# A graph attention kernel: slot sums through a same-node matrix on TensorE, block joins moved behind the loop

**Profile.** How to read it: one execution, slowest core, us unless ns; L and a number is a source line. 1 busy time by engine, 2 the same in 40 slices (tenths; PEclk the granted TensorE clock), 3 DMA queues, 4 the chain that set the end, 5 groups by cost and what they waited for, 6 DMA issues and landing times. The chain is left out here.

```text
span 3245.1 us, 42500 instructions
## 1 busy us (share of the span) xinstructions
PE 2513.1 (77%) x9839; PEld 1220.4 (38%) x9917; DVE 2716.2 (84%) x4184; ACT 2095.0 (65%) x6024; POOL 2107.7 (65%) x2036
## 2 busy tenths in 40 slices
PE   1168878888888877778888882699999739999990
PEld 0133333333333333333333332444444324444440
DVE  7279999999999999999999978588888817888883
ACT  0177777777777877777777752366666416666651
POOL 8688888888888888885222215277777247777743
PEclk9579999999999999999999995699999859999995
DMA  2122222222222222222111113344443122333320
GB/s 72 44 60 76 68 76 55 76 73 70 75 68 76 65 65 75 69 71 64 44 43 44 45 36 88 86 101 101 100 101 98 46 65 79 91 91 93 94 69 18
DMA packets 159354, 229.61 MB, mean 71 GB/s; under 512 B 51888, under 2 KB 107517, under 8 KB 159024
## 3 DMA queue, kind: packets, MB, share of 16 engines
q1 hardware_dynamic: 89238, 170.04, 16.5%
q0 software_dynamic: 70032, 58.66, 10.0%
HBM read 161.51 MB, written 66.82 MB: 70 GB/s over the span
## 5 line engine op out<-in xcount | busy, mean ns | idle before, releaser
L632 POOL DMA_INDIRECT record<-in_x,edge_in x758 | 874.6, 1154 | 218.2 <-issue 206.3
L1500 POOL DMA_INDIRECT got<-projected,message_at x720 | 695.1, 965 | 321.1 <-issue 217.6
L784 PE MATMUL bank<-pair,ident 128*128 128x512 f32 x1722 | 844.5, 608 | 0.0
L692 ACT ACTIVATE pair<-bank,runs 128x32 f32<-128x32 f32 x3936 | 726.4, 335 | 71.8 <-PE bank L796 71.8
L1533 PE MATMUL bank<-hot,x_parts 128*128 128x512 bf16 x2730 | 644.1, 380 | 44.8 <-ACT hot L1567 40.0
L865 DVE TENSOR_TENSOR pair<-bank,runs 128x512 f32<-128x512 f32 x738 | 463.9, 683 | 49.0 <-PE bank L804 48.5
L784 PEld LDWEIGHTS bank<-pair,ident 128*128 128x128 f32 x1722 | 328.0, 196 | 259.2 <-issue 251.9
L1533 PEld LDWEIGHTS bank<-hot,x_parts 128*128 128x128 bf16 x2808 | 276.4, 102 | 389.9 <-issue 132.4
L1563 ACT ACTIVATE distance<-layer_facts,minus_line 128x1024 bf16<-128x1024 f16 x312 | 341.0, 1140 | 37.0 <-DMA layer_facts<-fact_table 32.7
L1633 DVE SCALAR_TENSOR_TENSOR typed<-layer_facts,group_no,bank 128x512 f32<-128x512 uint8 x312 | 233.2, 748 | 136.3 <-PE bank L1541 129.0
L731 ACT ACTIVATE pair<-pair 128x1024 f32<-128x1024 f32 x246 | 246.7, 1051 | 110.3 <-DVE pair L922 110.3
(11 more groups left out here) (302 smaller groups left out, 3411.0 us busy)
## 6 DMA issues: line engine op xcount, KB each, us to landing
layer_facts<-fact_table SPq DMA_DIRECT2D x156, 512.0 KB, 3.7
row_sums<-stored SPq DMA_DIRECT2D x123, 256.0 KB, 2.1
records<-record SPq DMA_DIRECT2D x33, 816.0 KB, 4.2
record<-in_x,edge_in POOLq DMA_INDIRECT x806, 2.4
got<-projected,message_at POOLq DMA_INDIRECT x720, 2.5
restart_at<-restart_table SPq DMA_DIRECT2D x123, 64.0 KB, 3.2
edge_in<-in_edges SPq DMA_DIRECT2D x33, 216.0 KB, 2.7
inverse_rows<-inverse_table SPq DMA_DIRECT2D x48, 96.0 KB
```

Source lines behind the costliest of these rows:

```text
L632: pool.indirect_dma_start(m.record[t][:, c, X_AT:X_AT + FEATS], None, d.x, bass.IndirectOffsetOnAxis(m.edge_in[t][:, c, FEATS:FEATS + 1], ...
L692: last = a.activation(pair[u1][:, s, :, f * FEATS:(f + 1) * FEATS], act_ps[:, :].rearrange("p (c n) -> p c n", c=2)[:, :, f * FEATS:(f + 1 ...
L784: last = t.matmul(sums_ps[:, :], first_slot[v][:, :] if s == 0 else m.ident[:, :], pair[v][:, s, :, :].rearrange("p c n -> p (c n)"), star ...
L1500: pool.indirect_dma_start(got[i][:, s, :], None, m.projected[k], bass.IndirectOffsetOnAxis(m.message_at[:, n, s:s + 1], 0)).then_inc(got_i ...
```

**Starting point.**

- median of 3 runs: 3241.52 us (3241.37 to 3242.57)
- the profiled execution's own time: 3246.87 us
- its span: 3245.1 us
- VectorE busy, share of the span: 2716.2 us, 84%
- TensorE busy: 2513.1 us, 77%
- GpSimd busy: 2107.7 us, 65%
- ScalarE busy: 2095.0 us, 65%
- attention loop, by the timeline: about 160 to 1945 us
- 700 to 1100 us alone: VectorE, TensorE, GpSimd, ScalarE busy: 378.5, 325.9, 325.1, 316.1 of 400 us

**Computes.**

```python
w_m = (efeat @ W_msg + b_msg).reshape(E, in_f, -1)
w_a = (efeat @ W_attn + b_attn).reshape(E, in_f, -1)
h_src = feat[src][:, :, None]
e1 = w_m * h_src
e2 = w_a * h_src
seg_max = jax.ops.segment_max(e2, dst, num_segments=N)
ex = jnp.exp(e2 - seg_max[dst])
denom = jax.ops.segment_sum(ex, dst, num_segments=N)
attn = ex / denom[dst]
ft = jax.ops.segment_sum(e1 * attn, dst, num_segments=N)
return ft.sum(axis=1)
...
x = _layernorm(x + _L0_gnn_ref(...), axis=-1)
x = _layernorm(x + _L1_gnn_ref(...), axis=-1)
```

**Patch.** The sums of a row's slots are no longer scanned along the rows. A matrix `same` (128x128, one where two rows of a block have the same last row of their node in that block) takes the place of the identity in the eight adding matmuls, so that each row gets the sum over all its node's rows in the block. For this all rows of a node must share one maximum: a matrix `holds` picks, in a matmul of its own, the running maximum at the node's last row of the block. VectorE makes both matrices from a fetched row of facts and copies the turned maxima from PSUM to SBUF. The turns of the sums, the scan `carried`, `drop` and its exponential, and the turns back are gone; ScalarE's copy of the sums goes out directly. Nodes that span two blocks are joined behind the loop: two small matmuls in each block keep the maxima that this needs, factors are computed after the loop, and `middle` reads the sums at block ends, scans them, adds them to one row of each block and writes these rows back before the rows of nodes are fetched. `make_rows` computes the row facts. The copy that fills pads (`copy_predicated`) moves from behind the multiplications to behind the copy of the maxima. The multiplications are rewritten with parts of slots, with the same split of two and six.

```diff
 # make_rows, VectorE
-chain(v.tensor_scalar(restart[:, :], table_ps[:, 0:128], LOWEST, None, ALU.mult))
+chain(v.scalar_tensor_tensor(m.keep[:, 0:128], begin[:, :], float(EDGES), m.keep[:, 0:128], ALU.is_lt, ALU.mult))
+chain(v.tensor_scalar(row_facts[:, 0, :], m.keep[:, 0:128], -1.0, -LOWEST, ALU.add, ALU.mult))
+chain(v.tensor_tensor(upto[:, :], m.keep[:, 1:129], column_no[0:BLOCKS, :], ALU.mult))
+chain(v.tensor_tensor(upto[:, :], column_no[0:BLOCKS, :], upto[:, :], ALU.subtract))
+chain(v.tensor_tensor_scan(row_facts[:, 1, ::-1], m.keep[:, 1:129][:, ::-1], upto[:, ::-1], 127.0, ALU.mult, ALU.add))
 # attention, GpSimd: eight gathers in a row, and between them no longer
-g.tensor_tensor(drop[v1][:, :, :], m.peak[v1][:, :, 0:128],
-                restart[v1][:, :].unsqueeze(1).broadcast_to([128, 2, 128]), ALU.add).then_inc(restarted, 1)
-g.tensor_tensor(drop[v1][:, :, :], drop[v1][:, :, :], m.peak[v1][:, :, 1:129], ALU.subtract).then_inc(drop_ready, 1)
 # attention, ScalarE
-act.wait_ge(drop_ready, o1 + 1)
-a.activation(drop[v1][:, :, :], drop[v1][:, :, :], ACT.Exp).then_inc(drop_raised, 1)
-a.activation(first_slot[u][:, :], m.ident[:, :], ACT.Copy, scale=m.lead[:, bass.ds(n, 1)]).then_inc(first_ready, 1)
-a.activation(sums[v2][:, :], sums_ps[:, :], ACT.Copy).then_inc(sums_ready, 1)
+a.activation(stored[v2][:, :], sums_ps[:, :], ACT.Copy).then_inc(out_ready, 1)
-a.activation(stored[v3][:, :, :], back_ps, ACT.Copy).then_inc(out_ready, 1)
 # attention, TensorE
-last = t.matmul(sums_ps[:, :], first_slot[v][:, :] if s == 0 else m.ident[:, :], pair[v][:, s, :, :]...)
+last = t.matmul(sums_ps[:, :], same_first[v][:, :] if s == 0 else same[v][:, :], pair[v][:, s, :, :]...)
-for k in range(4):
-    last = t.transpose(sums_t_ps[:, k, :], sums[v2][:, k * 128:(k + 1) * 128], m.ident[:, :])
+pe.wait_ge(run_taken, n + 1)
+t.matmul(run_ps, holds[:, 0:128], run[:, :], start=True, stop=True).then_inc(run_held, 1)
+for h in range(2):
+    last = t.matmul(ends_ps[:, h, bass.ds(n, 1), :]..., run[:, h * 128:(h + 1) * 128], holds[:, 0:129:128], start=True, stop=True)
-for k in range(4):
-    last = t.transpose(back_ps[:, k, :], m.carried[v3][:, k, :], m.ident[:, :])
 # attention, VectorE: behind the multiplications
-v.copy_predicated(runs[u2][:, 1:SLOTS, :], ...)
 # behind the row maxima
+v.tensor_tensor(same[u][:, :], end_of, m.own_end[:, bass.ds(n, 1)].broadcast_to([128, 128]), ALU.is_equal)
+v.tensor_tensor(same_first[u][:, :], same[u][:, :], m.lead[:, bass.ds(n, 1)].broadcast_to([128, 128]), ALU.mult)
+v.tensor_scalar(holds[:, 0:128], end_of, m.row_id[:, 0:1], None, ALU.is_equal)
+    # the two scans of the maxima stand here now,
     v.tensor_tensor(pair[v1][:, :, 1, :], pair[v1][:, :, 1, :], pair[v1][:, :, 0, :], ALU.mult).then_inc(weighed, 1)
-    # and stood here, behind this copy:
-    v.tensor_copy(m.peak[u][:, :, 0:1], before[:, :, 128:129]).then_inc(peak_run, 1)
-for k in range(4):
-    last = v.tensor_tensor_scan(m.carried[v2][:, k, :], drop[v2][:, k % 2, :], sums_t_ps[:, k, :],
-                                before[:, k, 127:128], ALU.mult, ALU.add)
+dve.wait_ge(run_turned, n + 1)
+v.tensor_copy(run[:, :], back_ps).then_inc(run_taken, 1)
+v.copy_predicated(runs[u2][:, 1:SLOTS, :], ...)
+dve.wait_ge(run_held, n + 1)
     v.tensor_tensor(pair[u][:, :, 0, :], pair[u][:, :, 0, :], run_ps..., ALU.subtract).then_inc(shifted, 1)
 # behind the loop, VectorE and ScalarE: about ten small operations (the factors `decay`, `decay_whole`)
 # middle
+pool.indirect_dma_start(first_rows, None, m.row_sums, ...m.first_end...).then_inc(firsts_in, 16)
+pool.wait_ge(firsts_ready, 1)
+pool.indirect_dma_start(m.row_sums, ...m.first_end..., first_rows, None).then_inc(firsts_out, 16)
+pool.wait_ge(firsts_out, 16)
 for b in range(NB):
     pool.indirect_dma_start(rows[:, b, :, :]..., None, m.row_sums, ...node_last...)
+sp.dma_start(end_sums..., m.row_sums...[:, 127, :]).then_inc(ends_in, 16)          # SyncE
+pe.wait_ge(firsts_ready, 1)                                                          # TensorE, ahead of the counts
+dve.wait_ge(end_sums_turned, 1)                                                      # VectorE, ahead of its first work
+for k in range(4):
+    chain(v.tensor_tensor_scan(reached[:, k, 1:], m.decay_whole[:, k % 2, :], end_sums_ps[:, k, :], 0.0, ALU.mult, ALU.add))
```

More of the change, by code:

```diff
@@ L36 @@
 RUN = SLOTS * FEATS
-ACT_SLOTS = (0, 1)
-VEC_SLOTS = tuple(s for s in range(SLOTS) if s not in ACT_SLOTS)
+ACT_PARTS = ((0, 0, FEATS), (1, 0, FEATS))
+VEC_PARTS = tuple((s, 0, FEATS) for s in range(len(ACT_PARTS), SLOTS))
 NP, NB = 125, 25
@@ L145, in build @@
         m.lead = sb("lead", [128, BLOCKS])
+        m.own_end = sb("own_end", [128, BLOCKS])
+        m.row_id = sb("row_id", [128, 1])
+        m.ones_col = sb("ones_col", [BLOCKS, 128])
+        m.first_end = sb("first_end", [BLOCKS, 1], I32)
+        m.decay = sb("decay", [128, 2, BLOCKS])
+        m.decay_whole = sb("decay_whole", [128, 2, BLOCKS])
         m.keep = sb("keep", [BLOCKS, 129])
@@ L178, in build @@
             m.peak = [chunk_sb(f"run_peak{u}", [128, 2, 129]) for u in range(RING)]
-            m.carried = [chunk_sb(f"carried{u}", [128, 4, 128]) for u in range(RING)]
             make_rows(nc, d, m, sem)
@@ L335, in _ @@
                 chain(nc.gpsimd.memset(m.peak[RING - 1][:, :, 128:129], LOWEST))
-                chain(nc.gpsimd.memset(m.carried[RING - 1][:, :, :], 0.0))
+                chain(nc.gpsimd.memset(m.ones_col[:, :], 1.0))
+                chain(nc.gpsimd.iota(id_i[:, :], pattern=[[1, 1]], base=0, channel_multiplier=1))
                 nc.gpsimd.memset(m.keep[:, 128:129], 1.0).then_inc(constants, 1)
@@ L501, in _ @@
                 v.tensor_tensor(length[:, 127:128], begin_next[:, :], begin[:, 127:128], ALU.subtract).then_inc(rows_ready, 1)
-                dve.wait_ge(rows_turned, 2)
+                chain(v.tensor_tensor(first_end[:, :], row_no[:, 0:1], row_facts[:, 1, 0:1], ALU.add))
+                chain(v.tensor_copy(m.first_end[:, :], first_end[:, :]))
+                chain(v.tensor_copy(m.row_id[:, :], id_i[:, :]))
+                dve.wait_ge(rows_turned, 3)
+                chain(v.tensor_copy(m.own_end[:, :], own_end_ps))
                 chain(v.tensor_copy(m.facts[:, :, 0], begin_ps))
@@ L526, in attention @@
         higher = ctx.enter_context(nc.sbuf_tensor("higher", [128, 6, CHANNELS], F32))
[L527 to L531, removed]
+        row_facts = ring("row_facts_at", [128, 2, 128])
+        stored = ring("stored", [128, 2 * CHANNELS])
+        same = ring("same_node", [128, 128])
+        same_first = ring("same_node_first", [128, 128])
+        holds = ctx.enter_context(nc.sbuf_tensor("holds", [128, 129], F32))
+        run = ctx.enter_context(nc.sbuf_tensor("run_rows", [128, CHANNELS], F32))
+        begins = ctx.enter_context(nc.sbuf_tensor("chain_begins", [BLOCKS, 2, BLOCKS], F32))
+        through = ctx.enter_context(nc.sbuf_tensor("chain_through", [BLOCKS, 128], F32))
         codes = [r[:, :, 0:CODE_WORDS].bitcast(BF16) for r in runs]
@@ L564, in shifted_by, with weights_of, made_at @@
             return q, u, q * RING + u
+        def weights_of(part):
+            s, low, high = part
+            return m.coded_w[:, :].rearrange("k (c n) -> k c n", c=2)[:, :, low * FEATS:high * FEATS]
+        def made_at(bank, part):
+            s, low, high = part
+            return bank[:, 0:2 * (high - low) * FEATS].rearrange("p (c n) -> p c n", c=2)
         def is_block(n):
@@ L588, in steps @@
                     step(q, u, None, None)
-            for n in range(RING * PLAIN[1], BLOCKS + 4):
+            for n in range(RING * PLAIN[1], BLOCKS + 3):
                 step(n // RING, n % RING, None, None)
@@ L652, in step @@
                         at_least(pool, records_out, 16 * (k - 2 * AHEAD + 1))
[L653 to L658, removed]
-                        g.tensor_tensor(drop[v1][:, :, :], m.peak[v1][:, :, 0:128],
-                                        restart[v1][:, :].unsqueeze(1).broadcast_to([128, 2, 128]), ALU.add).then_inc(restarted, 1)
-                        pool.wait_ge(restarted, o1 + 1)
-                        g.tensor_tensor(drop[v1][:, :, :], drop[v1][:, :, :], m.peak[v1][:, :, 1:129], ALU.subtract).then_inc(drop_ready, 1)
-                    fetch_x(range(u * SLOTS + 4, u * SLOTS + SLOTS))
+                    fetch_x(range(u * SLOTS, u * SLOTS + SLOTS))
                     if n >= 0:
                         fetch_runs()
-                for n in range(-RING, BLOCKS + 4):
+                for n in range(-RING, BLOCKS):
                     step(n)
@@ L685, in times_source @@
                             return
-                        s = ACT_SLOTS[i]
+                        s, low, high = ACT_PARTS[i]
+                        made = made_at(act_ps, ACT_PARTS[i])
                         if i == 0:
@@ L690, in times_source @@
                         act.wait_ge(act_weights, NA * n1 + i + 1)
```

(109 more changed lines are left out.)

122 lines of the change are left out of this document (76 added, 46 removed).

**Outcome.** The kernel now needs 8.1% more time.

| | before | after |
|---|---|---|
| median | 3241.20 us (8 runs) | 3501.72 us (3499.40 to 3504.29, 8 runs) |
| ratio, 95% interval | | 1.0813 (1.0798 to 1.0827) |
| span of the profiled execution | 3245.1 us | 3498.9 us |
| VectorE busy in the span | 2716.2 us | 2685.7 us |
| GpSimd, ScalarE busy in the span | 2107.7, 2095.0 us | 1964.7, 1960.7 us |

The kernel became 8.1% slower, though VectorE, GpSimd and ScalarE all have less to do. The first scans of the maxima stand at 168.98 us before and 168.67 us after, so `make_rows` cost nothing. From there to the last store of sums the time went from 1775 to 2022 us, 247 us or 2.0 us in each of the 123 blocks; another 9 us lie between the loop and the old work of `middle`. The two profiled executions differ by 254 us in their spans, the medians by 260.

A forecast was written before the change was run, and what follows sets the result against it. VectorE and GpSimd were taken as both full in the attention loop, at 14.5 us a block. About 95 chunk blocks gaining 0.8 us and 27 others 0.4 give 87, less 8 and 5, plus 3: 77 us less, 3165 us, range 3115 to 3225.

The forecast's parts named there:

- Two round trips to TensorE: Attention loop: scans of maxima wait behind 0.75 us of fills, the subtraction behind a 0.7 us pad fill; 0.3 us allowed.
- The case named for the other side: Loop: TensorE, held at copied maxima and late with turned ones, costs VectorE 1.5 us more per block; 3350 us, slower 0.10.
- VectorE's own work: Loop block: four scans (1.55 us, 0.14 waiting) and a 0.1 copy go, 1.1 is added; with waits, 0.4 us gained.
- The relief of GpSimd and ScalarE: Chunk blocks: GpSimd freed of 1.5 us, ScalarE of its 1.7 us wait for `drop`; another 0.4 us gained per block.
- Fixed parts: Outside the loop: counts in `middle` about 8 us later, row facts and factors 5 more, one fewer drain step 3 back.
- The rivals: Experiments' alternatives for the loss: adding matmuls slow from same-node weights, or the wait alone through order, at any clock; no chances.

**Why the prediction was wrong.**

**The main cause.** The change was forecast to save 77 us and cost 260. The new copy of the turned maxima stands on VectorE behind a multiplication of 2.27 us, and TensorE, which works in order, waits for that copy: 2.27 us of nothing in every block. Around this wait, in 40 of the 49 blocks between 700 and 1500 us, its granted clock falls from 1.00 to 0.50 (2.4 to 1.2 GHz), in three neighbouring blocks for 3.3 to 6.8 us, so that it adds the slots slowly, and VectorE, which needs the product behind these sums, waits for it, 1.7 us a block on average where it was 0.4. With only matmuls that nobody reads put into that wait, the clock stayed at 1.00 and the kernel took 3314.1 us in place of 3501.7: 188 us of the loss, 1.5 us a block, are the clock's, and by estimate some 20 us more, since these matmuls outlast the wait and cost VectorE 0.17 us in each of the 123 blocks. The changed kernel itself says the same: the blocks in which the clock did not fall last 14.67 us, the others 16.3 to 17.8, with the same wait in all. With the copy moved ahead of the multiplication and the smaller waits that are left filled, the kernel took 3226.5 us, 275 us less than the change and 0.5% less than the kernel before.

The Trainium skill, page "TensorE: Matmul & The Clock Gate", section "HAM oscillation — how this bites in real kernels", describes a loop that waits in each tile and starts each tile throttled. This trace agrees in kind: the loop's mean granted clock fell from 0.98 to 0.88, in about five blocks of six anew, here around a semaphore wait for VectorE and not for a transfer.

**The step that failed.** The prediction priced what the new trips to TensorE cost VectorE: "Two round trips to TensorE also have less work to cover them ... I allow 0.3 us for both." VectorE's idle time in a block rose from 0.8 to 3.0 us, by 2.2, seven times the allowance. The trips were priced as latencies seen from VectorE. What was not followed was TensorE's side: which instruction its list stops at, for how long, and at what clock the work behind that wait runs; for the clock the sum had no term. The wait ahead of the subtraction was small, 0.5 us, and so was that ahead of the scans, 0.3; the loss came one step later, at the multiplications, where VectorE's wait rose from 0.4 to 1.7 us and the sum had none. The clock is not all of the miss: a block with chunks was forecast at 13.7 us, and even those in which the clock did not fall took 14.67.

**The case named for the other side.** The prediction gave as its strongest opposite that TensorE, held at the copied maxima, makes VectorE wait 1.5 us more in every block. That is what happened, with 2.2 us more. It stood at 3350 us, without the clock, with a chance of 0.10. That TensorE would be held for about 2.3 us was no risk but certain from the program order known beforehand (multiplication, then copy, with TensorE's wait directly behind the turns); what that hold costs was not: with the clock at 1.00 it left a block at 14.67 us, near the 14.5 of before.

**VectorE's own work.** Forecast, without the allowance for waits: 1.55 and 0.1 us a block gone and about 1.1 added, 0.55 less. Measured: 13.7 to 13.3 us, 0.4 less, the right way and a little short. The three matrix operations took 0.29 to 0.34 us each in place of 0.2 to 0.28, and the copy 0.42 for 0.38, 1.4 us in all.

**The relief of GpSimd and ScalarE.** Forecast: another 0.4 us in each chunk block. GpSimd and ScalarE did lose the work (GpSimd's busy share between 700 and 1500 us fell from 82% to 66%), but at a block of 16.3 us it could bring nothing. With the copy moved ahead of the multiplication and TensorE's waits filled, chunk blocks last 14.2 us against 14.5, a gain of 0.3 and not 0.8. Blocks without chunks, between 1690 and 1810 us, last 14.16 us there against 13.64 before: they lose 0.5 us where 0.4 of gain was forecast. VectorE is idle for about 0.5 us of such a block before (386.15 us busy of 400 between 1500 and 1900 us) and 1.2 us there (365.20 of 400). So in these blocks more than the reduced busy time is given back to waits, even without the clock. The trip of the row maxima takes most of that: the scan waits 0.46 us for the turned maxima in such a block, where it did not wait before, because the three matrix operations that now cover the trip (0.85 us in all) are shorter than the multiplication of 2.28 us that did. In the chunk blocks that have one more operation of 0.55 us there, the scan did not wait. Another 0.2 us pass between two of VectorE's own operations.

**Fixed parts.** `middle` was forecast to start its work 8 us later and did so by 9; the later gathers of rows did fit into their slack: the counts that VectorE waits for begin 255 us later than before and the whole execution ends 254 us later, so nothing behind them was held up further. Row facts ahead of the loop and the factors behind it were forecast to cost 5 us more. The row facts cost nothing, since the first scans stand at 168.7 us against 169.0, and the factors are within the 9 us.

**The rivals.** With the identity as weights of the slot sums in place of the same-node matrix, which leaves out the sums over a node's rows, the kernel took 3503.8 us: the new weights cost nothing. With the copy moved ahead of the multiplication, but nothing filled, it took 3292.7 us: two waits of 0.7 us were left on TensorE, and in about one block of three the clock still fell to 0.50 and made 15.8 us out of 14.2; filling these two waits as well brought it to 3226.5 us, and five blocks in a row lasted 14.2 us each.

**What to carry to other kernels.**

Before an operation is moved on one engine, follow the list of the engine that waits for it: an in-order engine that waits for the last of a row of operations is idle for all of them, however short the one that it needs. If that engine is TensorE, price the work behind the wait at the clock that it may have fallen to, and look at the granted clock in windows shorter than a block, over several blocks: neighbours can differ. A run in which the wait is filled with matmuls that nobody reads tells the price of the clock from that of the order at once.

**What the runs showed of the hardware.**

Between 700 and 1500 us TensorE was as busy as before, 637.24 against 641.35 us, and yet its mean granted clock was 0.88 against 0.98. In the kernel after, TensorE had one wait of 2.27 us in each block, and its clock fell in five blocks of six. With two waits of 0.7 us in its place the clock fell in about one block of three, and with these waits filled it did not fall.

The length of one wait does not decide it. In the changed kernel the same 2.27 us were followed by a fall or not, in a series that repeats every six blocks, and the fall began in one block inside the wait, in others 1.0 and 1.6 us behind it, when TensorE was already working again without a gap. So in the timeline the slow matmuls need not stand next to a wait. The kernel before also falls at times: a wait of 2.59 us for the turned features, up to 1011.78 us, left the clock at 1.00, and one of 2.03 us in the next block, up to 1026.49, was followed by this:

```profile
1028.00:1029.00 1.00, 1.00 (x2) 0.41 (x2) 1.00 (x2) 1.00 (x8) 0.83 (x1) 0.50 0.08 7
```

Why the change's wait met the fall so much more often than the waits of the kernel before is not shown by any run.
